# Contracting the channels of an attention stage as 128 + 64, and the projection ahead of the first head's transposes

## The edit

The query and key product now contracts channels 0 to 127 in one matmul and channels 128 to 191 in another that uses 64 array rows. The last 64 channels are loaded twice, so that after the transpose they lie on partitions 0 to 63 and on 64 to 127; queries use the first copy, keys the second, and the 64-row matmuls alternate between them. The values contract 128 + 128 channels, with zero weights for the second copy. Each load of x becomes two. The projection of the group behind is issued ahead of the first head's transposes.

```diff
-        wqk = sb("wqk", [KC, 2, 4, P])
-        wqkg = sb("wqkg", [KC, 2, 4, P])
...
+        wqk = sb("wqk", [P, 4, P])
+        wqkg = sb("wqkg", [P, 4, P])
+        few_qk = sb("few_qk", [P, 2, P])
+        few_qkg = sb("few_qkg", [P, 2, P])
+        wv = sb("wv", [P, 2, C])
...
-        xs = sb("xs", [P, 2, QT, C])
-        xT = sb("xT", [KC, 2, GS])
+        xs = sb("xs", [P, 2, QT, 2 * P])
+        xT = sb("xT", [P, 2, GS])
...
                 def load(g, half):
                     sp.wait_ge(s_X, g + 1)
-                    sp.dma_start(xs[:, half, :, :], xs_v[bass.ds(g, 1)]
+                    sp.dma_start(xs[:, half, :, 0:C], xs_v[bass.ds(g, 1)]
+                                 .rearrange("a p t c -> (a p) t c")).then_inc(xs_in[half], 16)
+                    sp.dma_start(xs[:, half, :, C:2 * P], xs_v[bass.ds(g, 1), :, :, P:C]
                                  .rearrange("a p t c -> (a p) t c")).then_inc(xs_in[half], 16)
...
                     for t in range(QT):
-                        for k in range(2):
-                            mm = nc.tensor.transpose(pX[:, k, t * P:(t + 1) * P], xs[:, half, t, k * KC:(k + 1) * KC],
-                                                     ident[:, :])
+                        px = slice(t * P, (t + 1) * P)
+                        nc.tensor.transpose(pX[:, 0, px], xs[:, half, t, 0:P], ident[:, :])
+                        mm = nc.tensor.transpose(pX[:, 1, px], xs[:, half, t, P:2 * P], ident[:, :])
                     mm.then_inc(s_X, 1)
 
                 def queries_keys(f):
                     te.wait_ge(s_xc, f + 2)
                     te.wait_ge(s_qk, f + 1)
                     for m in range(4):
-                        for k in range(2):
-                            mm = nc.tensor.matmul(pQK[:, m, :], wqkg[:, k, m, :], xT[:, k, :], start=(k == 0),
-                                                  stop=(k == 1))
+                        nc.tensor.matmul(pQK[:, m, :], wqkg[:, m, :], xT[:, 0, :], start=(m % 2 == 0), stop=False)
+                    for i in range(2):
+                        for w in range(2):
+                            few = slice(w * FEW, (w + 1) * FEW)
+                            mm = nc.tensor.matmul(pQK[:, 2 * w + i, :], few_qkg[few, i, :], xT[few, 1, :], start=False,
+                                                  stop=(i == 1))
                     mm.then_inc(s_QK, 1)
...
                     scores(g, half, 1)
-                    turned(g, 0)
                     if before:
                         project(g - 1)
+                    turned(g, 0)
                     turned(g, 1)
```

More of the change, by code:

```diff
@@ L784, in phase_attend @@
         ones = sb("ones", [1, P])
-        g1 = sb("g1", [KC, 2])
-        b1 = sb("b1", [KC, 2])
-        b1w = sb("b1w", [KC, 2, P])
-        wqk = sb("wqk", [KC, 2, 4, P])
-        wqkg = sb("wqkg", [KC, 2, 4, P])
-        wv = sb("wv", [KC, 2, C])
-        wvg = sb("wvg", [KC, 2, C])
+        FEW = C - P
+        g1 = sb("g1", [P, 2])
+        b1 = sb("b1", [P, 2])
+        b1w = sb("b1w", [P, 2, P])
+        wqk = sb("wqk", [P, 4, P])
[3 more added lines that the diff above has]
+        wv = sb("wv", [P, 2, C])
+        wvg = sb("wvg", [P, 2, C])
         wp = sb("wp", [P, 2, C])
@@ L811, in phase_attend @@
         y = sb("y", [P, QT, C])
-        pX = ps("pX", [KC, 2, GS])
+        pX = ps("pX", [P, 2, GS])
         pQK = ps("pQK", [P, 4, GS])
@@ L888, in _ @@
                 wqkv, wb = a["L0_conv_wqkv_w"], a["L0_conv_wqkv_b"]
-                sp.wait_ge(cleared, 3)
+                sp.wait_ge(cleared, 5)
                 with nc.allow_non_contiguous_dma("small constants"):
-                    for k in range(2):
-                        for w in range(2):
-                            con_in(wqk[:, k, 2 * w:2 * w + 2, :].rearrange("p m (u e) -> p (m u) e", u=2)[:, :, 0:HD],
-                                   wqkv[k * KC:(k + 1) * KC, w * C:(w + 1) * C].rearrange("p (h e) -> p h e", h=HEADS))
+                    for w in range(2):
+                        con_in(wqk[:, 2 * w:2 * w + 2, :].rearrange("p m (u e) -> p (m u) e", u=2)[:, :, 0:HD],
+                               wqkv[0:P, w * C:(w + 1) * C].rearrange("p (h e) -> p h e", h=HEADS))
+                        con_in(few_qk[w * FEW:(w + 1) * FEW, :, :].rearrange("p m (u e) -> p (m u) e", u=2)[:, :, 0:HD],
+                               wqkv[P:C, w * C:(w + 1) * C].rearrange("p (h e) -> p h e", h=HEADS))
                     for u in range(2):
@@ L897, in _ @@
                                wb[0:2 * C].rearrange("(m u e) -> u e m", u=2, e=HD)[u])
-                    con_in(wv[:, :, :], wqkv[:, 2 * C:3 * C].rearrange("(k p) n -> p k n", k=2))
+                    con_in(wv[:, 0, :], wqkv[0:P, 2 * C:3 * C])
+                    con_in(wv[0:FEW, 1, :], wqkv[P:C, 2 * C:3 * C])
                     for u in range(2):
@@ L901, in _ @@
                                a["L0_conv_proj_w"].rearrange("(p u e) n -> u e p n", u=2, e=HD)[u])
-                    con_in(g1[:, :], a["L0_conv_g1"].rearrange("(k p) -> p k", k=2))
-                    con_in(b1[:, :], a["L0_conv_b1"].rearrange("(k p) -> p k", k=2))
+                    for t, v in ((g1, a["L0_conv_g1"]), (b1, a["L0_conv_b1"])):
+                        con_in(t[:, 0:1], v[0:P].rearrange("(p o) -> p o", o=1))
+                        for w in range(2):
+                            con_in(t[w * FEW:(w + 1) * FEW, 1:2], v[P:C].rearrange("(p o) -> p o", o=1))
                     con_in(brow[:, 0:C], wb[2 * C:3 * C].rearrange("(a n) -> a n", a=1))
@@ L1066, in _ @@
                 te.wait_ge(made, 3)
-                te.wait_ge(con, 16 * 14)
+                te.wait_ge(con, 16 * 19)
                 te.wait_ge(pre_dv, 1)
                 for m in range(4):
-                    for k in range(2):
[L1071 to L1074, removed]
+                    few = slice(m // 2 * FEW, (m // 2 + 1) * FEW)
+                    nc.tensor.matmul(pQK[:, m, 0:1], wqk[:, m, :], b1[:, 0:1], start=True, stop=False).then_inc(pre_pe, 1)
+                    nc.tensor.matmul(pQK[:, m, 0:1], few_qk[few, m % 2, :], b1[few, 1:2], start=False,
+                                     stop=True).then_inc(pre_pe, 1)
+                nc.tensor.matmul(pO[:, 0, 0:C], b1w[:, 0, :], wv[:, 0, :], start=True, stop=False)
+                nc.tensor.matmul(pO[:, 0, 0:C], b1w[0:FEW, 1, :], wv[0:FEW, 1, :], start=False, stop=False)
                 nc.tensor.matmul(pO[:, 0, 0:C], ones[:, :], brow[:, 0:C], start=False, stop=True).then_inc(pre_pe, 1)
@@ L1080, in rows_turned @@
                 def rows_turned(gg, half, f):
-                    te.wait_ge(xs_in[half], gg * 16 + 16)
+                    te.wait_ge(xs_in[half], gg * 32 + 32)
                     te.wait_ge(s_xc, f + 1)
                     for t in range(QT):
-                        for k in range(2):
-                            mm = nc.tensor.transpose(pX[:, k, t * P:(t + 1) * P], xs[:, half, t, k * KC:(k + 1) * KC],
-                                                     ident[:, :])
+                        px = slice(t * P, (t + 1) * P)
+                        nc.tensor.transpose(pX[:, 0, px], xs[:, half, t, 0:P], ident[:, :])
+                        mm = nc.tensor.transpose(pX[:, 1, px], xs[:, half, t, P:2 * P], ident[:, :])
                     mm.then_inc(s_X, 1)
@@ L1101, in values @@
                     for t in range(QT):
+                        px = slice(t * P, (t + 1) * P)
                         for k in range(2):
-                            mm = nc.tensor.matmul(mV[:, t, :], xT[:, k, t * P:(t + 1) * P], wvg[:, k, :],
-                                                  start=(k == 0), stop=(k == 1))
+                            mm = nc.tensor.matmul(mV[:, t, :], xT[:, k, px], wvg[:, k, :], start=(k == 0), stop=(k == 1))
                     mm.then_inc(s_V, 1)
@@ L1242, in _ @@
                 ve.sem_inc(s_V, 1)
-                nc.vector.memset(wqk[:, :, :, :], 0.0).then_inc(cleared, 1)
+                nc.vector.memset(wqk[:, :, :], 0.0).then_inc(cleared, 1)
+                nc.vector.memset(few_qk[:, :, :], 0.0).then_inc(cleared, 1)
+                nc.vector.memset(wv[:, 1, :], 0.0).then_inc(cleared, 1)
                 nc.vector.memset(bqk0[:, :], 0.0).then_inc(cleared, 1)
                 nc.vector.memset(wp[:, :, :], 0.0).then_inc(cleared, 1)
-                ve.wait_ge(con, 16 * 14)
-                nc.vector.tensor_copy(b1w[:, :, :], b1[:, :].unsqueeze(2).to_broadcast([KC, 2, P])).then_inc(pre_dv, 1)
+                ve.wait_ge(con, 16 * 19)
+                nc.vector.tensor_copy(b1w[:, :, :], b1[:, :].unsqueeze(2).to_broadcast([P, 2, P])).then_inc(pre_dv, 1)
+                nc.vector.tensor_scalar(wqkg[:, :, :], wqk[:, :, :], g1[:, 0:1], None, ALU.mult)
+                nc.vector.tensor_scalar(few_qkg[:, :, :], few_qk[:, :, :], g1[:, 1:2], None, ALU.mult)
                 for k in range(2):
```

(3 more changed lines are left out.)

## The computation

```
xn  = layernorm(x) * g1 + b1                  # (b, n, 192)
qkv = xn @ wqkv_w + wqkv_b                    # 192 -> 3 * 192
shuf = qkv rows sorted by category; groups of GS = 256 rows
attn = softmax(q2 @ k2.T * 48 ** -0.5)        # per group and head, 256 x 256
o = attn @ v2                                 # rows x 192
x_aca = o (rows put back) @ proj_w + proj_b   # 192 -> 192
```

## Where the time went without the edit

| | |
|---|---|
| median of 3 runs | 6696.11 us |
| profiled execution | 6701.31 us (span 6699.3 us) |
| TensorE busy, whole span | 5725.5 us (85%) |
| VectorE, ScalarE busy, whole span | 3481.2 us (52%), 2567.2 us (38%) |
| attention stage, first to last query and key matmul | 1006.5 to 2832.4 us |
| in 1800 to 2000 us: TensorE, VectorE, ScalarE busy | 190.58, 113.75, 102.24 us |
| granted TensorE clock from 1400 us to the stage's end | 1.00 |
| granted clock in 1006 to 1200 us | 0.86 |
| DMA share in 1800 to 2000 us | 0.41 |

### Profiler output for the unedited kernel

One profiled execution on the slowest core, in us unless ns is written; L12 is line 12 of the kernel. 1 busy time (PEld: TensorE's weight loads), 2 busy tenths in 40 slices (PEclk: granted clock), 3 DMA queues, 4 the chain that ended last, 5 costly groups with the idle time before them and its releaser, 6 DMA issues. The chain is left out here.

```text
span 6699.3 us, 104605 instructions
## 1 busy us (share of the span) xinstructions
PE 5725.5 (85%) x35982; PEld 4174.8 (62%) x35982; DVE 3481.2 (52%) x8322; ACT 2567.2 (38%) x5597; POOL 1700.4 (25%) x1916
## 2 busy tenths in 40 slices
PE   7886768999999999988988889888798985998937
PEld 4544536677777777676776767767687873455412
DVE  6889876555555555532222322321454544977732
ACT  4554533455555555542332423320000002577323
POOL 0009448640000000011102011020222225395621
PEclk8777768999999999989999999995899997999968
DMA  4443652464444420078787787872778775576767
GB/s 105 118 117 91 191 151 72 135 191 114 115 114 115 114 79 28 25 207 250 224 250 225 218 257 218 253 223 95 199 205 216 199 217 215 170 211 165 231 197 238
DMA packets 980109, 1131.44 MB, mean 169 GB/s; under 512 B 245665, under 2 KB 822632, under 8 KB 957546
## 3 DMA queue, kind: packets, MB, share of 16 engines
q1 hardware_dynamic: 722144, 872.29, 43.8%
q0 software_dynamic: 68224, 180.44, 9.1%
q10 hardware_dynamic: 189450, 74.79, 5.0%
HBM read 708.14 MB, written 479.33 MB: 177 GB/s over the span
## 5 line engine op out<-in xcount | busy, mean ns | idle before, releaser
L1717 DVE TENSOR_TENSOR f_g<-f_g,f_h 128x2048 f32<-128x2048 f32 x98 | 224.6, 2292 | 854.6 <-ACT f_g L1660 854.6
L1915 PE MATMUL j_p<-j_w,j_s 128*128 128x192 f32 x3072 | 563.1, 335 | 96.8 <-DMA j_std<-summed_pixels 96.8
L1430 POOL DMA_DIRECT2D f_side<-f_h x392 | 230.4, 595 | 1554.4 <-ACT f_h L1652 753.7
L1915 PEld LDWEIGHTS j_p<-j_w,j_s 128*128 128x128 f32 x3072 | 520.6, 196 | 122.0 <-DMA j_std<-summed_pixels 97.4
L1273 DVE TENSOR_REDUCE a_mxs<-a_pS 128x4 f32<-128x1024 f32 x256 | 313.4, 1224 | 522.4 <-PE a_pS L1112 522.4
L1207 ACT ACTIVATE a_eT<-a_pT 128x512 f32<-128x512 f32 x512 | 305.2, 596 | 683.4 <-PE a_pT L1121 683.4
L1609 PE MATMUL f_pB<-f_h,f_TB 32*128 32x240 f32 x1568 | 457.0, 413 | 113.0 <-DMA f_side<-f_h 45.3
L2487 DVE SCALAR_TENSOR_TENSOR w_pC<-w_u,w_wp,w_pC 128x289 f32<-128x289 f32 (+4 forms) x976 | 467.7, 554 | 81.6 <-PE w_pC L2385 79.3
L1660 ACT ACTIVATE f_g<-f_pB 128x2048 f32<-128x2048 f32 x98 | 183.9, 1877 | 840.3 <-DMA summed_pixels<-f_g 473.7
L2385 PE MATMUL w_pC<-w_u,w_diag 128*128 128x306 f32 (+4 forms) x1376 | 486.9, 492 | 7.8 <-DVE w_acc L2497 7.8
L1199 ACT ACTIVATE a_e<-a_pS,a_nmx 128x256 f32<-128x256 f32 x1024 | 473.9, 474 | 43.4 <-DVE a_nmx L1274 43.3
(11 more groups left out here) (303 smaller groups left out, 12364.5 us busy)
## 6 DMA issues: line engine op xcount, KB each, us to landing
summed_pixels<-f_g SPq DMA_DIRECT2D x98, 1024.0 KB, 12.0
j_s<-summed_pixels SPq DMA_DIRECT2D x128, 768.0 KB
tile_weights<-taps_flat SPq DMA_DIRECT2D x128, 392.0 KB
f_xn<-xhat_tiles SPq DMA_DIRECT2D x98, 512.0 KB, 3.8
f_TA<-tile_weights SPq DMA_DIRECT2D x98, 512.0 KB, 10.3
f_TB<-ring_weights SPq DMA_DIRECT2D x98, 512.0 KB, 11.6
f_g<-xhat_tiles SPq DMA_DIRECT2D x96, 512.0 KB, 3.7
ring_weights<-taps_flat SPq DMA_DIRECT2D x112, 392.0 KB
```

The lines of the kernel that those rows point to most:

```text
L1915: nc.tensor.matmul(dst, s[:, n % 2, px, c, b * P:(b + 1) * P], w2[:, c, :], start=(c == 0), stop=False)
```

## Expected

TensorE was taken to bound the attention stage; 0.75 us saved on the product less 0.50 for the moved projection gave net 0.25 to 0.32 us a turn, 38 us taken over 128 turns: 6658 us, range 6635 to 6684.

## Timing with the edit

Run time went down by 0.77%.

The changed kernel takes 6647.77 us (median of 4 runs, 6636.71 to 6653.84) against 6697.17 us before in the same comparison (4 runs), 49.4 us less: ratio 0.9923, 95% interval 0.9905 to 0.9942. The prediction was 6658 us, 6635 to 6684. The profiled execution took 6653.84 us, with a span of 6651.8 us.

A forecast was written before the change was run, and what follows sets the result against it.

The forecast's parts named there:

- TensorE sets the pace: Attention stage, about 1006 to 2832 us: TensorE busy 190.6 of every 200 us, in turns of about 14.0 us.
- Counting all 128: Attention stage: the net gain of 0.25 to 0.32 us a turn applies to 128 turns, one for each group.
- The product of queries and keys shrinks from 3.65 to 2.90 us: Each attention turn: eight 128-row passes take 1.83 us, eight alternating 64-row passes 1.07, so the product takes 0.75 less.
- The price of a paired pass, 0.134 us: Query and key product: 64-row passes alternating between array halves cost what the 48-row scores passes do, 8 in 1.07 us.
- The scores had to wait for ScalarE's exponentials: Scores of pair 1: second head's exponentials end at 2005.74, before the product's new end (about 2006.05), so the gain reaches them.
- ScalarE's copy of the first head's transposes shows: Between the first two heads' transposes: 0.76 us to the copy's start, copy 0.60, second head 1.41 us after the first.
- The cost: Moved projection: the stretch with projection and transposes up to the values goes from 2.70 to 3.20 us, 0.50 worse.
- The values' wait for y: Before the values in each turn: they no longer wait 0.31 us for VectorE's y.
- The second load of x and the wider transposes and values cost nothing: Attention turn: transposes, values and their copies keep their counts; the second, small load of x hides behind a turn.
- The sum: Attention stage: net 0.25 to 0.32 us a turn, 32 to 41 us over 128 turns, taken as 38.

## Looking back

### Why the prediction was right, and where its terms were off

The main cause of the measured 49.4 us is that the last 64 channels are contracted on both halves of TensorE's array at the same time. With everything of the change but the moved projection, the kernel took 6606.3 us against 6701.3, 95 us less, and a turn (the work on one group of rows) 13.13 us instead of 13.99. With all of the change, but the 64-row matmuls all on one half (the keys then take the queries' weights for these channels, so the result is another one), it took 6755.4 us, and the product of queries and keys was back at 3.65 us and the turn at 14.44. The moved projection works against the gain: alone on the kernel before it cost 60 us (6761.4 us) and also made a turn 14.44 us, 0.45 more. In the stage the two add up: 102.9 us less and 53.9 us more, against 50.0 us less for both together.

**TensorE sets the pace: right for 116 turns of 128.** Their time fell by 0.41 us each (13.99 to 13.58 in the turn at 2003 us). **Counting all 128 was wrong.** Before the change the first turns already took up to 21.5 us, and the first 11 gained 1.0 us in all: TensorE was busy 12 us less in them (163.0 to 150.8), and waits filled the time. What it waited for longest was VectorE, whose normalisations took 869 ns each in 1080 to 1200 us instead of 351 while GpSimd computed sort positions, in rounds of 20.3 to 20.4 us. Turns 5 to 11 took 20.5 us on average before the change, 20.4 with it and 20.3 with the projection put back: about one of GpSimd's rounds each, whatever TensorE had to do. The table of the stage had a sign of this, TensorE's granted clock at 0.86 in the first 200 us, which was read over. The Trainium skill, GPSIMD Engine Reference, section Specifications, says that GpSimd and VectorE share SBUF interfaces, and that VectorE instructions in a two-port mode or with two SBUF inputs contend there. The trace agrees in part: two kinds of instruction that read and write SBUF slowed down (869 and 1047 ns against 351 and 169), and the maxima, which read PSUM, kept their 1224 ns; but the reciprocals, which read and write SBUF too, kept theirs (154 against 159 ns), and the mode of an instruction shows in no run here. That the interface is the cause was not tested by a run.

**The product of queries and keys shrinks from 3.65 to 2.90 us: right,** it took 2.89. The price of a paired pass, 0.134 us, came from the scores of the same trace, which already used both halves. That the sum is right to 0.01 us is partly luck. The 8 full passes took 1.92 us instead of 1.83, and the 8 paired ones 0.97 instead of 1.07. The starts of the passes tell why: inside a block they lie 0.216 us apart (for half rows, pair from pair), but 0.31 us at the step from full to half rows, and 0.32 us behind the first pass of the new kind. A mean over 16 full passes, or over a block with full rows on both sides, spreads these extra 0.1 us differently. **The gain of this term was still too small, 0.75 us instead of 0.87.** The scores behind the product became shorter as well, 0.96 instead of 1.07 us, because the passes ahead of them now use half the rows too. The scores had to wait for ScalarE's exponentials all the same, and these were done in time, as forecast (at 2007.15 us, the scores start at 2007.46). The Trainium skill, TensorEngine Tiling (Array Packing), section Tiling Modes, says that tiles work independently and that a change of tiling mode drains the array. The trace is in line with both: 8 paired passes take 0.97 us and 8 on one half about 1.7, and a block of half-row passes is 0.11 us shorter when half-row passes stand ahead of it.

**ScalarE's copy of the first head's transposes shows once the projection no longer stands over it: right.** The wait for it is 0.77 us, and the second head starts 1.37 us after the first (1.41 predicted). **The cost was 0.46 us, not 0.50.** The projection, now behind the half-row scores, took 1.40 us instead of 1.30, so the stretch up to the values grew by 0.56 us. But the values then took 0.10 us less, 1.40 instead of 1.50, as they follow the transposes without a wait and their first weights are loaded beforehand (at 2011.57 us, the pass at 2011.68). The values' wait for y, the projection with its bias that VectorE copies out of the shared PSUM tile, did go, as said.

**The second load of x and the wider transposes and values cost nothing: right.** The part of the turn that holds the transposes of x is 5.07 us in both, the values take 1.50 us with 128 rows as with 96 when they start after the same wait, and TensorE waits for no load in 1600 to 2700 us.

**The sum.** Forecast was a net of 0.25 to 0.32 us in 128 turns, taken as 38 us. Measured were 50.0 us over the stage: 1.0 in the first 11 turns, 1.4 in the twelfth and 0.41 in each of the other 115. The gain of a turn was taken too small and too many turns were counted; the two errors partly cancel, and to that extent it is luck that the time was met within about 10 us. The direction did not hang on it.

### What to carry to other kernels

Where a contraction does not fill the array, cut it into a full part and a rest that fits one half, put a copy of the rest's data on the other half, and let two independent products share the array; the price of such a pass is read from any block of the trace that already does it. Work that stands between two users of one PSUM tile hides the copy between them, so moving it means asking what the gap will show: here 0.77 us for 0.31 saved. And before a saving per turn is multiplied by the number of turns, the turns of the trace should be listed one by one.

### What the runs showed of the hardware

- TensorE does not keep to program order between the two halves of its array. With two matmuls on the low half ahead of two on the high half, all eight passes still took 0.97 us and the kernel 6650.9 us; with the whole rest on the low half, a scores pass started at 2004.36 us, ahead of a product pass at 2004.57 that precedes it in the program, and the last scores pass in the program started ahead of two others. VectorE's maxima, which wait for the scores, still began 0.43 us after the start of the pass that started last (2005.86 against 2005.43 us), as in the changed kernel (2008.54 against 2008.11). The Trainium skill, TensorE: Matmul & The Clock Gate, section Part 3: Packing small matmuls — row/col tiling, says that matmuls start and end strictly in program order. These two runs differ from it in the starts of matmuls on different halves, and the measurement decides.
- The number of rows does not change what a pass of 256 columns takes: about 0.22 us with 96, with 128 and with 64 rows on one half, at granted clock 1.00.
- Between full and half rows the steps from start to start grow by about 0.1 us, once into the new kind and once behind its first pass (0.31 and 0.32 us instead of 0.22).
- Beside GpSimd's work on the sort positions VectorE's normalisation took 2.5 times as long on average (869 against 351 ns), and in one place two of them took 5.65 us instead of 0.62. Where an instruction on 4 columns took 3.72 us, it ended at 1092.35 us, 0.03 us behind a multiplication of GpSimd. The reciprocals (154 against 159 ns) and the maxima (1224 ns) did not slow down.
